# Expert weights of two mixture layers loaded by SyncE behind the attentions instead of by GpSimd during them

**Trace summary.** The page is one execution under the profiler, slowest core; times in us unless marked ns, Lnnn a source line. Parts: engine busy times, 40 slices in busy tenths (PEclk is TensorE's granted clock), DMA queues, the critical chain, the costliest instruction groups (busy, mean ns, idle before and its releaser), DMA issues.

```text
span 640.0 us, 14685 instructions
## 1 busy us (share of the span) xinstructions
PE 497.0 (78%) x4837; PEld 345.5 (54%) x4843; DVE 423.0 (66%) x1908; ACT 275.6 (43%) x532; POOL 199.8 (31%) x286
## 2 busy tenths in 40 slices
PE   5579979999998666489344988889889635799872
PEld 3244756677676554479311455555556534577661
DVE  7656868788867566732154787758786678888610
ACT  3343656666664222124104366647677430222331
POOL 5423863111110022278820142202120000233573
PEclk9679989999999555669765999869899755598987
DMA  6452453333310401223452225324330030011131
GB/s 168 129 118 76 102 189 112 126 108 105 99 35 2 136 26 51 82 76 39 38 136 83 66 65 153 119 75 121 97 114 5 19 113 2 20 19 19 29 42 16
DMA packets 46166, 50.03 MB, mean 78 GB/s; under 512 B 7425, under 2 KB 38082, under 8 KB 46114
## 3 DMA queue, kind: packets, MB, share of 16 engines
q1 hardware_dynamic: 35938, 31.87, 17.3%
q0 software_dynamic: 10176, 17.50, 12.1%
HBM read 35.25 MB, written 13.70 MB: 76 GB/s over the span
## 4 chain that ended last, share of the span: by engine, by line
DVE 34%; PE 29%; issue 15%; DMA 10%; POOL 8%; SPq 2%; ACT 2%; DVEq 1%; POOLq 0%; ACTq 0%
DVE xn L1536 5%; DMA qs<-m 4%; PE ps L662 4%; PE ps L698 4%; PE ps L678 3%; POOL xn L2094 3%; DVE qs L1705 3%; PE ps L500 2%; PE ps L829 2%; POOL acc L2099 2%; DVE mx L1541 2%; SPq L426 2%; PE ps L820 2%; PE ps L950 2%; DVE mx L1536 1%
## 5 line engine op out<-in xcount | busy, mean ns | idle before, releaser
L1536 DVE CUSTOM_DVE_ANT_0 xn<-ps,bias 128x256 f32<-128x256 f32 x256 | 96.2, 417 | 32.2 <-issue 31.0
L662 PE MATMUL ps<-ks,qs 72*128 72x256 bf16 x512 | 102.5, 283 | 15.3 <-DMA qs<-qimg 14.2
L678 PE MATMUL ps<-qs,ks 75*128 75x256 bf16 x512 | 102.0, 279 | 7.3 <-DMA qs<-m 7.2
L1541 DVE TENSOR_REDUCE mx<-ps 128x2 f32<-128x512 f32 x128 | 83.9, 678 | 30.0 <-PE ps L662 29.7
L1207 ACT ACTIVATE pbuf<-ps 128x512 f32<-128x512 f32 x128 | 69.5, 594 | 45.2 <-PE ps L682 45.2
L1211 ACT ACTIVATE pbuf<-ps 128x1024 f32<-128x1024 f32 x64 | 65.7, 1026 | 32.0 <-PE ps L678 31.4
L2060 POOL TENSOR_TENSOR on<-oq,rec 128x64 f32<-128x64 f32 (+1 forms) x64 | 18.8, 295 | 194.1 <-DVE rec L1572 194.1
L662 PEld LDWEIGHTS ps<-ks,qs 72*128 72x128 bf16 x512 | 43.7, 100 | 59.1 <-issue 21.3
L698 PE MATMUL ps<-pbuf,vb 128*32 128x256 f32 x1024 | 72.3, 402 | 1.6 <-DVE mr L1559 1.0
L678 PEld LDWEIGHTS ps<-qs,ks 75*128 75x128 bf16 x512 | 50.0, 99 | 21.9 <-DMA qs<-m 8.7
L682 PE MATMUL ps<-biasT,minus 128*128 128x256 bf16 x256 | 61.1, 275 | 0.0
(11 more groups left out here) (311 smaller groups left out, 947.4 us busy)
## 6 DMA issues: line engine op xcount, KB each, us to landing
ks<-kimg SPq DMA_DIRECT2D x96, 96.0 KB
w<-in_L_ffn_w POOLq DMA_DIRECT2D x32, 256.0 KB, 4.3
qs<-qimg SPq DMA_DIRECT2D x28, 288.0 KB
kimg<-parts SPq DMA_DIRECT2D x16, 192.0 KB, 2.7
qimg<-parts POOLq DMA_DIRECT2D x8, 192.0 KB, 3.4
qs<-m SPq DMA_DIRECT2D x96, 4.0 KB, 2.2
qimg<-parts SPq DMA_DIRECT2D x8, 192.0 KB, 2.6
qs<-qimg POOLq DMA_DIRECT2D x4, 288.0 KB, 9.7
```

What stands on the lines that cost most here:

```text
L662: mm = pe.matmul(o, qs[0:PAIRS, slot // 2, c0 + st * P:c0 + st * P + P], ks[0:PAIRS, slot // 2, c0:c0 + S], start=True, stop=True)
L678: mm = pe.matmul(o, ks[0:ROWS, slot // 2, h * S + tt * P:h * S + tt * P + P], qs[0:ROWS, slot // 2, h * S:h * S + S], start=True, stop=l == 1)
L1536: ins = ve.tensor_tensor_reduce(flat_xn[:, (h % 2 * 2 + st) * S:(h % 2 * 2 + st + 1) * S], ps[:, h % 2, st * S:st * S + S], bias[:, st, :] ...
L1541: ins = ve.tensor_reduce(mx[:, w % 2, 2 * h:2 * h + 2], ps[:, h % 2, :].rearrange("p (a b) -> p a b", a=2), AX.X, ALU.max)
```

**Timings so far.**

| what | value |
|---|---|
| time, median of 3 runs | 649.28 us |
| the profiled execution | 641.66 us, span 640.0 us |
| TensorE busy | 497.0 us (78%) |
| VectorE busy | 423.0 us (66%) |
| ScalarE busy | 275.6 us (43%) |
| GpSimd busy | 199.8 us (31%) |
| SyncE's queue | 31.87 MB, 17.3% of 16 DMA engines |
| GpSimd's queue | 17.50 MB, 12.1% |
| mean granted TensorE clock | 0.827 |

**Reference program.**

```python
x = x + L0_xattn(layernorm(x), ctx, mask)
# L0_ffn: G, idx = top_k(softmax(x @ router).T, 256)
#         h = relu(x[idx] @ w1 + b1);  y.at[idx].add((h @ w2 + b2) * G)
x = x + L0_ffn(layernorm(x))
x = x + L1_xattn(layernorm(x), ctx)
# L1_ffn: for e in range(8): idx = top_k(scores[:, e] of tokens not yet taken, 256)
#         routed = x[idx];  out = routed + gelu(layer_norm(routed) @ w1 + b1) @ w2 + b2
x = x + L1_ffn(layernorm(x))
```

**Patch.** The loads leave GpSimd's batches and are issued by SyncE: for the first layer all eight experts between the store of x and the store of the score rows; for the second layer two experts between the stores of xaug and of the output, and six behind the latter. Each load is cut by expert as before. TensorE's wait for the second layer's weights moves from ahead of the first routing step into the third, ahead of the first expert's first matmul.

```diff
@@ -384,6 +384,11 @@
                 sp.dma_start(dst[:, 4 * c:4 * c + 4, :], dview(a[name])[:, 4 * c:4 * c + 4, :]
                              ).then_inc(done[c], 16)
 
+            def load_expert(l, e):
+                sp.dma_start(w1[:, e, :], a[f"L{l}_ffn_w1"][e]).then_inc(ld[f"ffn{l}"], 16)
+                sp.dma_start(w2[:, e * FC:(e + 1) * FC, :], a[f"L{l}_ffn_w2"][e]
+                             .rearrange("(c p) d -> p c d", p=P)).then_inc(ld[f"ffn{l}"], 16)
+
             def reload(dst, src, done):
                 rows = src.rearrange("(i p) d -> p i d", p=P)
                 for c in range(4):
@@ -455,6 +460,8 @@
             attention(0)
             sp.wait_ge(res_added, NG)
             sp.dma_start(acc.rearrange("(i p) d -> p i d", p=P), x[:]).then_inc(x_moved, 16)
+            for e in range(E):
+                load_expert(0, e)
             sp.wait_ge(sc_ready, 1)
             sp.dma_start(xaug.rearrange("(i p) c -> p i c", p=P), xn[:]).then_inc(aug_out, 16)
             for c in range(NCH):
@@ -475,8 +482,12 @@
             sp.wait_ge(normed, 8)
             sp.wait_ge(normed_act, 2)
             sp.dma_start(xaug.rearrange("(i p) c -> p i c", p=P)[:, :, 0:D], on[:]).then_inc(aug_out, 16)
+            for e in range(2):
+                load_expert(1, e)
             sp.wait_ge(res_out, 3)
             sp.dma_start(dview(out), x[:]).then_inc(stored, 16)
+            for e in range(2, E):
+                load_expert(1, e)
 
 
         @block.tensor
@@ -993,6 +1004,8 @@
                         late_list(e - 1)
                 left_over(e)
                 tie_order(e)
+                if e == 2:
+                    pe.wait_ge(ld["ffn1"], 32 * E)
                 if e >= 2:
                     late_hidden(e - 2, 0)
 
@@ -1054,7 +1067,6 @@
             pe.wait_ge(y_ready, E)
             attention(1)
             router(1)
-            pe.wait_ge(ld["ffn1"], 32 * E)
             for e in range(SR):
                 expert_step(e)
             last_experts()
@@ -2024,15 +2036,6 @@
                     link(gp.tensor_tensor(b2_pick[:], identf[0:72, 0:E], identf[0:72, 32:32 + E], ALU.add))
                     link(gp.tensor_tensor(b2_pick[:], b2_pick[:], identf[0:72, 64:64 + E], ALU.add))
 
-            def load_expert(l, it, e):
-
-                es = slice(e, e + 1) if it is None else bass.ds(it * 2 + e, 1)
-                cs = slice(e * FC, (e + 1) * FC) if it is None else bass.ds(it * 2 * FC + e * FC, FC)
-                gp.dma_start(w1[:, es, :], a[f"L{l}_ffn_w1"].rearrange("e d f -> d e f")[:, es, :]
-                             ).then_inc(ld[f"ffn{l}"], 16)
-                gp.dma_start(w2[:, cs, :], a[f"L{l}_ffn_w2"].rearrange("e (c p) d -> p (e c) d", p=P)
-                             [:, cs, :]).then_inc(ld[f"ffn{l}"], 16)
-
             def add_to_residual(l, half):
 
                 rows = x[:, 8 * half:8 * half + 8, :]
@@ -2061,13 +2064,11 @@
                                      rec[:, q % 2, :].rearrange("p (i h) -> p i h", i=2).unsqueeze(3)
                                      .to_broadcast([P, 2, 4, HD]), ALU.mult).then_inc(A["o_norm"], 1)
 
-                def batch(it, b, experts=(), more=True):
+                def batch(it, b, more=True):
                     for q in range(4 * b, 4 * b + 4):
                         normalise(it, q)
                         if l == 0 and it is None and q < 8:
                             constant_piece(q)
-                    for e in experts:
-                        load_expert(l, it, e)
                     if more:
                         copy(it, b + 2)
 
@@ -2081,11 +2082,11 @@
                     gp.wait_ge(ln_act, 4)
                     add_to_residual(1, 0)
                     add_to_residual(1, 1).then_inc(res_out, 1)
-                batch(None, 0, experts=(0, 6))
-                batch(None, 1, experts=(1, 7))
+                batch(None, 0)
+                batch(None, 1)
                 with gp.Fori(0, B // 2 - 2) as it:
-                    batch(it, 2, experts=(2,))
-                    batch(it, 3, experts=(3,))
+                    batch(it, 2)
+                    batch(it, 3)
                 batch(None, B - 2, more=False)
                 batch(None, B - 1, more=False)
 
```

**Forecast.** TensorE was taken as the second attention's busiest engine, interrupted by transfers sharing DMA engines with expert loads. 649.3 - 5 (stalls) - 3 (slow clock) - 0.5 (first attention) = 640.8 us; predicted 641 us, range 633 to 650.

**Effect.** Run time went down by 3.6%.

The changed kernel took 628.16 us against 648.37 us (medians); the ratio is 0.9641, 95% interval 0.9544 to 0.9738. Ratios here leave out executions more than 1.5% above the fastest of their kernel, in this case the one of 634.0 us, so a ratio is not the quotient of the medians. The profiled executions differ by less, 631.75 against 641.66 us (spans 630.0 and 640.0 us), and the stages show why. The next two fences are the engines by stretch, first of the kernel before, then of the changed one. The stretches are the first attention with its router, the first search, the second attention with its router (from the first row-maximum matmul to the last ones of the router), and two parts of the second routing. The columns are length, busy us of TensorE, weight load, VectorE, ScalarE and GpSimd, the granted TensorE clock, the busy share of the DMA engines, and GB/s.

What follows compares the result with a forecast made beforehand.

Steps and rivals of the forecast that it cites:

- the size of the stalls: Second attention: half of TensorE's 10.7 us of waits for row maxima and query stacks is due to loads, about 5 us saved.
- the price of the slow clock: Second attention, ten microseconds behind the second double load: clock 0.53 costs up to 4.7 us; 3 us counted as saved.
- The added loads: SyncE's 4 MB ahead of score rows and key images, and the second routing's loads: 0 us of cost counted.
- the feared outcome: First search: 23 us of loads delay key images, search waits about 8 us, time stays 649 us; within 1% given 0.40.
- the 0.5 us that the forecast gave them: First attention: only 3.0 + 2.1 us of such stalls, so 0.5 us counted as saved by taking its loads away.

**Why the prediction was right in its mechanism and wrong in its size.**

**Main cause.** The second layer's expert weights, 4 MB issued by GpSimd during the second attention, shared the DMA engines with the small row-maxima transfers and the query stacks that TensorE needs next. With these loads alone moved, the kernel took 626.9 us against 648.1 us, as much as the whole change (628.2 against 648.4 us). The stretch of the second attention and its router took 164.0 to 168.0 us in three profiled executions with the loads in it and 148.4 to 149.0 us in three without.

**It is the transfers, not GpSimd's issuing.** With GpSimd issuing as many transfers at the old places, but 8 KB in place of 256 KB each, the kernel kept its gain: 624.5 us, the stretch 148.4 us. GpSimd was 29.8 us busy in it, close to the 31.7 us of before. With only w1 of the second layer loaded in the attention (half of the bytes, a fifth of the rows) the stretch took 153.7 us. With one expert behind each batch in place of pairs it took 157.9 us, but two of the eight experts then came too late to hold up a transfer of row maxima. TensorE's waits for the two kinds of transfer go along: 10.7, 13.0 and 14.7 us with all loads as before, 7.8 one at a time, 4.5 with w1 alone, 2.1 to 2.4 without any. A row-maxima transfer of 4 KB landed 4.8 us after its issue behind each pair of experts, and in 1.7 to 2.4 us in the chain after the change. The Trainium skill, "DMA: Bandwidth & Descriptors", section "Issuing engines are not separate DMA queues", says that transfers run on the same 16 DMA engines and interleave, whichever engine started them. These runs agree: the loads sat in GpSimd's queue and the late transfers in SyncE's.

**The step that failed: the size of the stalls.** The forecast of 641 us (range 633 to 650) took half of 10.7 us of stalls as due to the loads, 5 us, without a row that gave the half. Measured, 10.7 fell to 2.4, so 8.3 us, nearly all, were due to them. The forecast looked at two late transfers, 4.82 us behind a pair and 2.17 us behind a single expert; the same chain had 4.78 us behind the other pair and 3.49, 3.35 and 1.71 us behind the other single ones. It also subtracted this from the median time while reading the stalls from one profiled execution, which at 641.7 us was quicker than all the timed ones (645.8 to 653.4). In a second profile of the same kernel the stalls were 13.0 us and the stretch 167.2 us, and with only the first layer's loads moved 14.7 and 168.0 us. Between that last one and the run with 8 KB transfers (148.4 us) lie 19.6 us: 12.2 us of idle TensorE (24.5 against 12.3) and 7.4 us of longer busy time (143.5 against 136.1).

**The second step that failed: the price of the slow clock.** The forecast priced one stretch of slow clock, ten microseconds at 0.53, at up to 4.7 us, and cut this to 3 us because VectorE and ScalarE would limit. In the profiled pair TensorE's busy time for the same work fell by 6.8 us (144.2 to 137.4), and in the pair just named by 7.4 us. The forecast's stretch was one of three. This is the first, in the kernel before, by single microseconds. The columns are length, busy us of TensorE, weight load, VectorE, ScalarE and GpSimd, the granted clock, the busy share of the DMA engines, and GB/s:

```profile
396.00:397.00 1.00, 1.00 (x20) 0.51 (x18) 1.00 (x2) 1.00 (x3) 0.00 (x0) 1.00 0.75 274
397.00:398.00 1.00, 0.37 (x8) 0.00 (x0) 0.12 (x1) 0.58 (x2) 0.00 (x0) 1.00 1.02 308
398.00:399.00 1.00, 0.00 (x0) 0.00 (x0) 0.00 (x0) 0.00 (x0) 0.00 (x0) 1.00 0.81 253
399.00:400.00 1.00, 0.38 (x2) 0.13 (x2) 0.00 (x0) 0.00 (x0) 0.00 (x0) 1.00 0.55 160
400.00:401.00 1.00, 0.25 (x3) 0.23 (x4) 0.80 (x2) 0.00 (x0) 0.11 (x1) 1.00 0.37 123
401.00:402.00 1.00, 1.00 (x12) 0.91 (x10) 0.38 (x1) 0.60 (x1) 0.19 (x1) 1.00 0.65 225
402.00:403.00 1.00, 1.00 (x8) 0.68 (x5) 0.96 (x4) 0.68 (x2) 0.00 (x0) 0.51 0.20 78
403.00:404.00 1.00, 1.00 (x10) 0.40 (x12) 1.00 (x3) 0.99 (x1) 0.00 (x0) 0.50 0.00 0
```

From 397 to 401 us TensorE works 1.0 us of four; the DMA engines are 1.02 and 0.81 busy in the first two of them. Then TensorE works on without a gap, from 402 us at half the clock. The same happens at 419 to 430 us, after 1.1 us of work in four, and at 453 to 457 us, after 0.4 us in two. Added up over single microseconds from 15 to 128 us into the attention, what the clock lacked to 1.00 is 8.5 us in this profile and 10.2 us in each of the two others with all the second layer's loads, 5.1 us with one expert behind each batch, 3.4 us with w1 alone, and nothing in the three without. As for the limit, after the change TensorE is busy 9.2 to 9.9 us of each 10 in the middle of the second attention and VectorE, the next, at most 9.3, so TensorE stays the busiest there. The Trainium skill, "TensorE: Matmul & The Clock Gate", section "Part 1: The HAM clock gate (the "warmup" mystery)", describes a clock with two levels, 1.2 and 2.4 GHz, that activity releases. The rows agree: single microseconds show 0.50 and 1.00, values in between stand where the level changed, and a mean like the 0.53 that the forecast read over ten microseconds mixes them. That the stalls cause the slow clock was not forced by a run of its own, and not every gap brought it: after 1.4 us of work in three (466 to 469 us) the clock stayed at 1.00.

**What held.** The added loads cost nothing behind the attentions, as forecast. The first search, from the router to the first gather, took 54.0 us with 115 GB/s as with 62, and the second routing up to its first gather 30.3 us with 180 GB/s as with 40. So the feared outcome, loads that hold back the key images and with them the first search, did not come. The first attention was rightly seen as nearly free of such stalls: its waits for row maxima fell from 2.1 to 0.6 us.

**What stays open.** With the first layer's loads alone moved, the time fell by 0.4 to 2.2% (642.1 against 648.1 us), more than the 0.5 us that the forecast gave them. Added to the 21 us of the second layer's that is more than the 20 us of both, so the size of this part is uncertain. The first attention with its router took 179.1 to 180.6 us in the three profiled executions with its loads, and 177.4, 177.6, 177.8, 179.2 and 182.1 in the five without, so the traces show only part of that. Why the same loads stall the first attention so much less was not tried; it has 61 us of matmuls for the bias that the second has not, which would leave the transfers more time, but that is only argued. Nor do the runs tell the bytes of the loads from their rows, or waiting on the DMA engines from waiting on the memory behind them.

**The two profiles and the two medians.** The profiled executions differ by 10 us and the medians by 20: the one before was quicker than all four that were timed (645.8 to 653.4 us), the one after slower than three of the other four (623.2 to 624.6 us). In these profiles the 15.0 us won in the second attention were partly lost to a lower clock elsewhere: the first attention 182.1 us at 0.93 against 180.6 at 0.95, the later routing 75.9 us at 0.78 against 73.1 at 0.88. The latter is no work of the change: the kernel before, profiled again, took 75.8 us there, also at 0.78. With 0.7 us of a later start, 15.0 - 1.5 - 2.8 - 0.7 gives the 10.0 us. Between that second profile of before and the one with the second layer's loads alone moved lie 17.6 us (spans 643.6 and 626.0), and the stretch is 18.2 us shorter (167.2 to 149.0), so there it is the whole of the gain.

**What to carry to other kernels.**

Bulk loads that no one needs yet are not free in a loop whose engine waits for small transfers just in time: move them to a stretch that waits for nothing from DMA. If that can't be done, move a part: with half of the bytes and four fifths of the rows gone, 28% of the loss was left here. Price a stall with the clock after it, since the engine that stalled may run its next stretch slower, and look through the whole stage for such places; here each microsecond of waiting for these transfers cost 1.6 to 1.8 (15.0 us of length for 8.3 us of waits in one pair, 19.6 for 12.6 in another). Before a saving is subtracted from a median, see whether the profiled execution is a typical one.

**What the runs showed that was not expected.**

The list of waits hides how long TensorE stood. In the first profile the longest single wait for the query stacks was 2.2 us and for the row maxima 1.5 us, but one wait followed the other: from 397 to 401 us and from 415 to 419 us TensorE worked about 1 us of four, and each time its clock fell to 0.50. Loads of 4 MB beside the first search (115 GB/s in all) and as many beside the second routing (180 GB/s) changed the length of neither by 0.1 us.
